# Loads of the prologue issued in turn, and the routing part's order of zeroed-tile matmuls and VectorE work, in a vision-transformer layer kernel

**Profiler page.** One profiled execution on the slowest core, in us unless ns is written; L12 is line 12 of the kernel. 1 busy time (PEld: TensorE's weight loads), 2 busy tenths in 40 slices (PEclk: granted clock), 3 DMA queues, 4 the chain that ended last, 5 costly groups with the idle time before them and its releaser, 6 DMA issues.

```text
span 296.7 us, 8987 instructions
## 1 busy us (share of the span) xinstructions
PE 281.9 (95%) x3286; PEld 234.6 (79%) x3286; DVE 221.5 (75%) x547; ACT 135.6 (46%) x324; POOL 156.1 (53%) x206
## 2 busy tenths in 40 slices
PE   8979799999999999999999999996989999999996
PEld 4658779899898989898989887862567888888875
DVE  0254939798897979797979796947499877777773
ACT  1103344746455455646464725313375565555330
POOL 0222421726364555546271725220689898898990
PEclk9999999999999999999999999998699999999999
DMA  6679320404030120303000000010021222222212
GB/s 195 219 286 416 95 94 1 117 3 116 4 94 26 25 94 12 107 2 118 23 3 25 2 24 3 6 37 0 12 50 50 70 68 61 67 64 68 57 52 62
DMA packets 13579, 20.98 MB, mean 71 GB/s; under 512 B 4154, under 2 KB 10886, under 8 KB 13282
## 3 DMA queue, kind: packets, MB, share of 16 engines
q1 hardware_dynamic: 10104, 17.56, 18.4%
q0 software_dynamic: 2160, 2.39, 3.5%
q10 hardware_dynamic: 1274, 0.48, 0.7%
HBM read 16.09 MB, written 4.31 MB: 69 GB/s over the span
## 4 chain that ended last, share of the span: by engine, by line
PE 66%; DVE 14%; ACT 12%; issue 5%; POOL 1%; ACTq 1%; DVEq 0%; POOLq 0%
PE work_ps L664 14%; PE turn_ps L914 6%; PE score_ps L900 6%; PE work_ps L761 6%; PE att_ps L914 6%; PE work_ps L900 5%; ACT k_x L526 5%; PE work_ps L681 4%; PE work_ps L702 3%; PE score_ps L651 3%; PE att_ps L753 3%; DVE xs L990 2%; DVE prob L1014 2%; DVE row_max L1009 2%; PE turn_ps L737 2%
## 5 line engine op out<-in xcount | busy, mean ns | idle before, releaser
L408 POOL TENSOR_TENSOR prob<-prob,inv_sum 128x444 f32<-128x444 f32 x32 | 29.8, 932 | 74.4 <-DVE inv_sum L1026 74.4
L664 PE MATMUL work_ps<-early 128*111 128x192 f32 x264 | 47.2, 328 | 0.0
L664 PEld LDWEIGHTS work_ps<-early 128*111 128x111 f32 x264 | 42.5, 178 | 0.9 <-DVE h L944 0.3
L531 ACT ACTIVATE prob<-prob 128x444 f32<-128x444 f32 x32 | 18.3, 573 | 50.2 <-DVE prob L1014 50.2
L474 POOL DMA_INDIRECT staged<-h_rows,row_i x27 | 34.1, 1262 | 7.3 <-issue 6.0
L1206 DVE TENSOR_TENSOR early<-hid,early 128x333 f16<-128x333 f32 x54 | 33.1, 613 | 1.9
L1204 DVE CAST early<-hid 128x333 f16<-128x333 f32 x54 | 21.1, 391 | 16.2 <-ACT hid L628 15.0
L702 PE MATMUL work_ps<-qkv_hl,xn_room 128*128 128x192 f16 x320 | 30.1, 246 | 0.2 <-DVE v_bd L999 0.2
L914 PE MATMUL turn_ps<-w_hl,early 128*128 x252 | 25.6, 246 | 2.0 <-DVE staged L1212 1.1
L702 PEld LDWEIGHTS work_ps<-qkv_hl,xn_room 128*128 128x128 f16 x320 | 26.1, 98 | 1.5 <-DVE v_bd L999 0.4
L970 DVE TENSOR_SCALAR xn<-h,mean_var,rstd 111x192 f32<-111x192 f32 x44 | 23.8, 581 | 2.5 <-POOL rstd L401 2.5
(11 more groups left out here) (129 smaller groups left out, 545.6 us busy)
## 6 DMA issues: line engine op xcount, KB each, us to landing
early<-in_x SPq DMA_DIRECT2D x10, 666.0 KB, 4.3
staged<-in_w SPq DMA_DIRECT2D x1, 2304.0 KB
out<-staged SPq DMA_DIRECT2D x75, 30.0 KB
staged<-in_w SPq DMA_DIRECT2D x1, 1728.0 KB
h_rows<-h SPq DMA_DIRECT2D x10, 144.0 KB
early<-in_tok_w SPq DMA_DIRECT2D x2, 288.0 KB, 3.6
early<-in_w_in SPq DMA_DIRECT2D x1, 576.0 KB, 8.5
staged<-h_rows,row_i POOLq DMA_INDIRECT x27, 3.6
```

The costliest lines, as they stand in the source:

```text
L408: pool.tensor_tensor(pr, pr, inv_sum[i % 2][:].unsqueeze(2).broadcast_to([128, HEADS, TOK]), ALU.mult).then_inc(prob_ready, 1)
L664: mm = pe.matmul(work_ps[2][0:TT, t * DIM:(t + 1) * DIM], x_sb[n % 2][:, t, k, :], tok_w_sb[:, k, :], start=(k == 0), stop=(k == PK - 1))
```

**Old kernel.**

| what | value |
|---|---|
| median of 3 runs | 300.56 us (299.96 to 300.77) |
| profiled execution, its own time | 298.87 us |
| span of its trace | 296.7 us |
| TensorE matmul busy | 281.9 us (95%) |
| VectorE busy | 221.5 us (75%) |
| ScalarE busy | 135.6 us (46%) |
| GpSimd busy | 156.1 us (53%) |
| shares of the chain that ended last | PE 66%, DVE 14%, ACT 12%, issue 5% |

**Computes.**

```python
h = tok(x, W, b, cls, pos)                 # patches @ W + b, class token, positions: [64, 37, 192]
w1 = w_in + 8.0 * (B_in @ A_in)            # LoRA folded into the weights; w_out likewise
h = h + attn(layernorm(h))                 # 12 heads
xn = layernorm(h)
scores = softmax(mean(xn, axis=1) @ Wg.T)  # [64, 3]
sel = argmax(scores)                       # one expert for each image
y = gelu(xn @ W1[sel] + b1[sel]) @ W2[sel] + b2[sel]
out = h + y * scores[sel]
```

**Change tried.** In the prologue the embedding weights and the first patches are loaded whole, in one transfer each, where there were five transfers; the input weights are issued when both have landed, the second patches when the input weights have, and ScalarE's loads but the first wait for the first two as well. The embedding waits for both loads at once. The seven zeroed-tile matmuls ahead of the embedding and the three within it go; the four behind it become ten. VectorE folds the LoRA product into the second half of the input weights after the first group's statistics, and normalises ahead of the first low half of the weights.

In the routing part the fillings of zeroed-tile matmuls become 8, 6 and 6, where they were 4, none and 8. VectorE's low halves of the last group (`low_halves2(NG - 1)`) and the table of the blocks' experts move behind the table of sources and the gate; the engines wait for the sources alone before they load them into registers, and for the experts later.

```diff
--- before.py
+++ after.py
@@ -198,8 +198,6 @@
         h_slot = staged[0:SR, 0:STILES * DIM].rearrange("p (t d) -> p t d", d=DIM)
 
         first_loaded = sem("first_loaded")
-        second_loaded = sem("second_loaded")
-        third_loaded = sem("third_loaded")
         w_in_loaded = sem("w_in_loaded")
         x_loaded = [sem(f"x_loaded{i}") for i in range(2)]
         embed_loaded = sem("embed_loaded")
@@ -330,17 +328,17 @@
         @block.sync
         def _(sp):
 
-            for half, loaded in ((slice(0, PK // 2), first_loaded), (slice(PK // 2, PK), second_loaded)):
-                sp.dma_start(tok_w_sb[:, half, :], tok_w[:, half, :]).then_inc(loaded, 16)
-                sp.dma_start(x_sb[0][:, 0, half, :], x[0][:, 0, half, :]).then_inc(loaded, 16)
-            sp.dma_start(x_sb[0][:, 1, :, :], x[0][:, 1, :, :]).then_inc(third_loaded, 16)
+            sp.dma_start(tok_w_sb[:], tok_w).then_inc(first_loaded, 16)
+            sp.dma_start(x_sb[0][:], x[0]).then_inc(first_loaded, 16)
+            sp.wait_ge(first_loaded, 32)
             sp.dma_start(w_in_sb[:], w_in).then_inc(w_in_loaded, 16)
-            sp.wait_ge(first_loaded, 32)
+            sp.wait_ge(w_in_loaded, 16)
             sp.dma_start(x_sb[1][:], x[1]).then_inc(x_loaded[1], 16)
             for dst, src in ((w_out_sb, w_out), (lora_out_sb, lora_out), (v_bias_sb, v_bias)):
                 sp.dma_start(dst[:], src).then_inc(lora_out_loaded, 16)
 
             sp.wait_ge(embedded, TILES)
+            sp.wait_ge(x_loaded[1], 16)
             sp.dma_start(x_sb[0][:], x[2]).then_inc(x_loaded[0], 16)
             for dst, src in ((w1_sb, w1), (w2_sb, w2)):
                 sp.dma_start(dst[:], src).then_inc(expert_loaded, 16)
@@ -457,13 +455,14 @@
             pool.wait_ge(qkv_low, 2)
             pool.memset(hid_hl[:, :, :, :, BW:HW].rearrange("p b k m t -> p (b k m) t"), 0.0).then_inc(hid_padded, 1)
 
-            pool.wait_ge(sources_ready, 2)
+            pool.wait_ge(sources_ready, 1)
             pool.wait_ge(xt_high[1], NG)
-            pool.wait_ge(xt_low[1], 2 * NG)
             source_regs = [pool.alloc_register(f"pool_source{i}") for i in range(OWN)]
 
             for j in range(2):
-                for k, start_at in enumerate(sources(pool, source_regs, j * BI + 2 * OWN)):
+                starts = sources(pool, source_regs, j * BI + 2 * OWN)
+                pool.wait_ge(xt_low[1], 2 * NG)
+                for k, start_at in enumerate(starts):
                     to = j * BI + 2 * OWN + k
                     pool.tensor_tensor(x_sorted[:, :, to * TOK:(to + 1) * TOK], xs[:, :, at(start_at, TOK)],
                                        one[:].unsqueeze(2).broadcast_to([128, 3, TOK]), ALU.mult)\
@@ -476,6 +475,7 @@
                                         bounds_check=ROWS - 1, oob_is_err=True).then_inc(h_gathered[t % GATHERS], 16)
 
             expert_regs = [pool.alloc_register(f"pool_expert{i}") for i in range(BLOCKS)]
+            pool.wait_ge(sources_ready, 2)
             e = experts(pool, expert_regs, 0)
             pool.wait_ge(rows_ready, 3)
             pool.wait_ge(h_stored, 16 * H_STORES)
@@ -497,6 +497,7 @@
         @block.scalar
         def _(act):
             act.dma_start(lora_in_sb[:], lora_in).then_inc(lora_loaded, 16)
+            act.wait_ge(first_loaded, 32)
             for dst, src in ((row_add_sb, row_add), (pos_sb, pos_rows)):
                 act.dma_start(dst[:], src).then_inc(embed_loaded, 16)
             for dst, src in ((ident32_sb, ident32), (q_bias_sb, q_bias), (k_bias_sb, k_bias), (k_sel_sb, k_sel),
@@ -608,13 +609,15 @@
             act.wait_ge(zeroed, ZEROED)
             act.activation(gelu_warm[:], neg_half[:], ACT.Gelu)
 
-            act.wait_ge(sources_ready, 2)
-            act.wait_ge(xt_low[1], 2 * NG)
+            act.wait_ge(sources_ready, 1)
             source_regs = [act.alloc_register(f"act_source{i}") for i in range(TI)]
 
             def sort(slots):
 
-                for to, start_at in zip(slots, sources(act, source_regs, slots[0])):
+                starts = sources(act, source_regs, slots[0])
+                if slots[0] == 0:
+                    act.wait_ge(xt_low[1], 2 * NG)
+                for to, start_at in zip(slots, starts):
                     act.activation(x_sorted[:, :, to * TOK:(to + 1) * TOK], xs[:, :, at(start_at, TOK)], ACT.Copy)\
                         .then_inc(sorted_act, 1)
 
@@ -629,6 +632,7 @@
                                scale=1.0 / SPLIT).then_inc(gelu_done, 1)
 
             expert_regs = [act.alloc_register(f"act_expert{i}") for i in range(BLOCKS)]
+            act.wait_ge(sources_ready, 2)
             e = experts(act, expert_regs, 0)
             for j in range(BLOCKS):
                 for m in range(FM):
@@ -654,13 +658,9 @@
 
                 if n > 0 and t == 0:
                     pe.wait_ge(x_loaded[n % 2], 16 * ((n + 1) // 2))
-                if n == 0 and t == 1:
-                    pe.wait_ge(third_loaded, 16)
+                if n == 0 and t == 0:
+                    pe.wait_ge(first_loaded, 32)
                 for k in chunks:
-                    if n == 0 and t == 0 and k == PK // 2:
-                        keep_busy(3, turn_ps)
-                    if n == 0 and t == 0 and k % (PK // 2) == 0:
-                        pe.wait_ge((first_loaded, second_loaded)[k > 0], 32)
                     mm = pe.matmul(work_ps[2][0:TT, t * DIM:(t + 1) * DIM], x_sb[n % 2][:, t, k, :],
                                    tok_w_sb[:, k, :], start=(k == 0), stop=(k == PK - 1))
                 if PK - 1 in chunks:
@@ -836,10 +836,9 @@
                     pe.matmul(lora_ps[2 * kc + s][:, 0:288], lora_in_sb[:, kc * 128:(kc + 1) * 128],
                               lora_in_sb[:, 256 + s * 288:256 + (s + 1) * 288], start=True, stop=True)\
                         .then_inc(lora_done, 1)
-            keep_busy(7, turn_ps)
             embed(0, 0)
             embed(0, 1)
-            keep_busy(4, turn_ps)
+            keep_busy(10, turn_ps)
             pe.wait_ge(h_ready, 1)
             embed(1, 0, range(PK // 2))
             pe.wait_ge(attn_loaded, 16 * ATTN_LOADS)
@@ -877,18 +876,19 @@
             pe.matmul(att_ps[0:IMAGES, 0:EXPERTS], order_sb[:, 0:IMAGES], chosen[:], start=True, stop=True)
             pe.matmul(att_ps[0:IMAGES, EXPERTS:2 * EXPERTS], order_sb[:, IMAGES:2 * IMAGES], chosen[:],
                       start=True, stop=True).then_inc(ranked, 1)
-            keep_busy(4)
+            keep_busy(8)
 
             pe.wait_ge(taken_ready, 1)
             pe.matmul(turn_ps[0:1, 0:SLOTS], row_index_sb[:, 0:1], taken[:, 0, :], start=True, stop=True)\
                 .then_inc(sources_spread, 1)
+            keep_busy(6)
             pe.wait_ge(taken_ready, 2)
             pe.matmul(work_ps[2][0:1, 2 * SLOTS:3 * SLOTS], ones_sb[:, 0:1], taken[:, 0, :], start=True, stop=True)
             pe.matmul(work_ps[2][0:1, 3 * SLOTS:4 * SLOTS], row_index_sb[:, SR:], taken[:, 0, :], start=True, stop=True)
             pe.matmul(work_ps[2][0:SR, 0:SLOTS], row_index_sb[:, 0:SR], taken[:, 0, :], start=True, stop=True)
             pe.matmul(work_ps[2][0:SR, SLOTS:2 * SLOTS], ones_sb[:], taken[:, 1, :], start=True, stop=True)\
                 .then_inc(rows_spread, 1)
-            keep_busy(8)
+            keep_busy(6)
 
             def hidden(j, e, m):
                 if j > 0:
@@ -1080,25 +1080,28 @@
 
             dve.memset(filler[:], 0.0).then_inc(filler_ready, 1)
             dve.memset(start[:, 0:1], 0.0).then_inc(start_zeroed, 1)
-            dve.wait_ge(w_in_loaded, 16)
-            for kc in range(2):
+            def full_rows(kc):
                 for s in range(2):
                     dve.wait_ge(lora_done, 2 * kc + s + 1)
                     w = w_in_sb[:, kc, s * 288:(s + 1) * 288]
                     dve.scalar_tensor_tensor(out=w, in0=lora_ps[2 * kc + s][:, 0:288], scalar=LORA, in1=w,
                                              op0=ALU.mult, op1=ALU.add).then_inc(qkv_full, 1)
+
+            dve.wait_ge(w_in_loaded, 16)
+            full_rows(0)
             dve.wait_ge(pos_added, 1)
             add_positions(0)
             moments(0, 0)
             aggregate(0, 0)
+            full_rows(1)
 
             def qkv_low_half(kc):
                 dve.wait_ge(qkv_high, kc + 1)
                 dve.scalar_tensor_tensor(out=qkv_hl[:, 1, kc, :], in0=w_in_sb[:, kc, :], scalar=SPLIT,
                                          in1=qkv_hl[:, 0, kc, :], op0=ALU.mult, op1=ALU.subtract).then_inc(qkv_low, 1)
 
+            norm(0, 0)
             qkv_low_half(0)
-            norm(0, 0)
             qkv_low_half(1)
             low_halves(0)
             dve.wait_ge(out_lora_done, 1)
@@ -1156,12 +1159,9 @@
             dve.tensor_scalar(taken[:, 0, :], steps_sb[:, ROUND + BLOCKS:ROUND + BLOCKS + SLOTS], place[:], None, ALU.is_equal)\
                 .then_inc(taken_ready, 1)
 
-            dve.wait_ge(xt_high[1], NG)
```

(8 more changed lines are left out.)

**Forecast.** TensorE was taken to bound the kernel in the prologue and after the routing, where its work waits behind zeroed-tile matmuls. 300.56 - 2.1 (prologue) - 2.1 (routing) = 296.4 us; predicted 296.3 us, range 294.3 to 298.6.

**After the run.** New time over old: 0.9766, so faster.

The change made the kernel faster: 293.12 us (292.68 to 293.28, four runs) against 300.66 us for the kernel before (299.96 to 300.92, four runs), a ratio of 0.9766 with a 95% interval of 0.9733 to 0.9799. (Against the median of 29 further executions of the kernel before, 300.23 us, the gain is 7.1 us.) The profiled execution took 292.68 us, its span is 290.9 us.

A forecast was written before the change was run, and what follows sets the result against it.

The forecast's parts named there:

- The prologue's gain, put at 2.1 us: Prologue: without the zeroed-tile matmuls the embedding, partly at half rate, ends near 13.6 instead of 15.69 us, gaining 2.1 us.
- The rival: Prologue: serial loads each still take 8.5 us, second embedding 8 us late, 306 us in all; chance of slower 0.06.
- The routing part's gain, put at 2.1 us: Routing: filled gaps hold the upper clock; VectorE's first half of the hidden rows starts near 211.8 instead of 213.91 us.
- VectorE sorts and writes the row tables 0.6 us later.: Routing: this VectorE delay of 0.6 us puts its first half of the hidden rows near 211.8 us, limiting the gain to 2.1.

**Why the prediction had the right sign and too small a gain.**

The main cause of the measured 7.5 us is the placing of the zeroed-tile matmuls, not the loads and not VectorE's order. With the prologue's part and the routing part's fillings, but VectorE's routing order as before, the kernel took 293.19 us, as with the whole change (293.12 us); with the whole change but the loads as before it took 292.45 us. The routing part's fillings alone brought 4.3 us (295.94 us) and held the granted clock at 1.000 in nine of ten executions; the prologue's part brought 2.75 us more. In the prologue the zeroed-tile matmuls were not taken out alone: VectorE's new order there went with them in every run that took them out.

**The prologue's gain, put at 2.1 us, had the right mechanism, and its size came out partly by luck.** The forecast was that TensorE still runs at half rate there, so that taking out 3.75 us of zeroed-tile matmuls gives back only part of them, 2.1 us by the end of the embedding. It did run so (24 embedding matmuls in 6.47 us, 0.27 us each, against 0.163 us later), but the embedding ends at 14.05 instead of 15.69 us, a gain of 1.64 us and 0.45 us later than forecast, since the rate rose later: at 0.33 and 0.163 us a matmul, an estimate, fifteen of the 24 ran at the lower rate, where twelve were forecast. What makes up for it was not forecast. The first group's scores end 2.00 us earlier (26.70 instead of 28.70 us): behind the embedding GpSimd's first step of the normalisation takes 0.20 us where it took 0.61. VectorE's new order puts another of its steps beside it, but that this is the reason was not tested. The routing part begins 2.24 us earlier; where the last 0.24 us arise was not followed.

**The loads in turn neither paid nor did harm that can be measured.** The rival was that each load in turn still takes 8.5 us, with landings at 7.6, 16.1 and 24.6 us. The chain shows transfers of 5.29, 4.41 and 5.65 us that end at 6.52, 10.95 and 16.62 us: the first two in time, the third with a wait of 0.55 us. Issued behind the first loads and not beside them, the weight load took 4.4 us from issue to landing, where it took 8.5. The Trainium skill (DMA: Bandwidth & Descriptors, Bandwidth) asks for transfers of at least 1 MiB to reach 75% of the peak; here five became two of 576 and 666 KB, still below that, and with the five put back the time was 292.45 us, so no run shows a gain from it.

**The routing part's gain, put at 2.1 us, was the term that was mis-sized: by the two traces it came to 3.4 us, and 5.3 us of the measured gain are not the prologue's** (7.54 less 2.24). The mechanism was as forecast: a gap without work lets the clock fall, and filling the gap holds it. In the trace before, TensorE had 0.30 us of work between 203.75 and 206.72 us, the granted clock fell to 0.50 (1.2 GHz), and the small matmuls and the last filling of eight then took 1.69 and 3.52 us; with the gaps filled it stayed at 1.00 (2.4 GHz), and they took 0.92 and 1.40 us, the filling being six. With the fillings alone the kernel took 295.94 us, 4.3 us less than before, its first expert matmuls at 208.96 instead of 211.93 us. Two steps made the term too small:

- *"VectorE sorts and writes the row tables 0.6 us later."* It did not. Counted from the start of the routing part, its first sorting copy starts when it did before (after 6.28 us, 6.27 before), and its last table 0.1 us earlier, since the last three of its six sorting copies took 0.43 us, where they took 0.70. VectorE's first half of the hidden rows so came 3.0 us earlier on that count, not 2.1.
- *The profiled execution of the kernel before was taken for the typical one.* It took 298.87 us, the median was 300.56: the table of times had the gap of 1.7 us, and it went unread. In 29 further executions the mean granted clock went from 0.994 to 0.977 and the span from 296.2 to 299.5 us; with the fillings alone, in the nine executions with the clock at 1.000, the span stayed within 293.1 to 294.5 us. So the change also takes away long executions that the one trace does not show: 1.35 us of the 7.54 lie between medians and profiled executions (the median lies 1.79 us above the profiled time before, 0.44 us after). How much of TensorE's time is at the lower clock explains only part of the spread: nineteen of the 29 have 0.988 or 0.989, as the profiled execution has, and spans of 296.2 to 298.6 us. What else differs between them stays open. The Trainium skill (TensorE: Matmul & The Clock Gate, Part 1) says of the start of a kernel that the number of matmuls at the lower rate varies from run to run. These executions show a like variation, in the mean granted clock, from a stretch late in the kernel.

The sum: 2.24 us ahead of the routing part, 3.37 in it, and 0.19 behind it as the remainder, make the 5.8 us by which the span fell; 0.39 us lie outside the spans of the two profiled executions; 1.35 us are the medians. The 0.39 us go with VectorE's order in the routing part: every execution of the three kernels that have it took 1.76 to 1.87 us more than its span, every recorded one of the others 2.11 to 2.25 us. Why is not shown.

**VectorE's order in the routing part adds nothing that can be measured to the whole.** Alone it gave 2.9 us, which looks like much. But alone it leaves TensorE a shorter time without work (a wait of 0.93 instead of 1.92 us ahead of the small matmuls), and nine of ten executions then have a mean clock of 0.994, where before most had 0.989 or 0.977. Where the fillings hold the clock already, putting the old order back cost 0.07 us, within the spread. The prologue's part alone gave 4.2 us, but only 2.75 us on top of the fillings. So fillings, order and prologue alone gave 4.3, 2.9 and 4.2 us, 11.4 in sum, and together 7.5: they overlap. That they overlap on the stretch at the lower clock fits the granted clock, which was 1.000 in every execution of the kernels that have the prologue's part and the fillings together.

What stays open: with only the last filling cut from eight to two the kernel took 296.82 us. That filling both stood in front of the expert matmuls and ran at half rate; the clock still fell in all ten executions, and this run does not tell how much of the filling's cost is which. Nor was it tried whether the last filling is needed at all once the gaps ahead of it are filled.

**What to carry to other kernels.**

Where the granted clock falls within a trace, look at several executions, not at one: if the profiled time lies beside the median by nearly as much as the gain in question, that execution is not a typical one, and a change that removes the slow stretch can gain more, or less, than the one trace shows. Parts of a change that all shorten such a stretch must be tested with the stretch already gone; alone, each takes credit for it. In this kernel zeroed-tile matmuls held the clock where TensorE would wait for small steps of another engine, but ahead of work whose operands were there they delayed it: first place them in the gaps, then try whether those at the end are still needed.

**What the runs showed of the hardware that was not expected.**

- A stretch at the lower clock came at different places of an unchanged part of the program: with only the prologue changed, the routing part beginning 2.35 us earlier, the fall came later in it in the profiled execution, with the last filling at 2.52 instead of 3.53 us. Whether the earlier start did that, or the difference from execution to execution, is not shown.
- At the start of the kernel the windows give a granted clock of 1.00, but zeroed-tile matmuls took 0.44 us each up to 10.75 us and 0.22 us from 12.10 us on: that the engine is at the lower rate there is seen in the durations alone.
- VectorE's sorting copies took 0.18 to 0.41 us for the same shape. After the change the last three, which start from 206.81 us on, took 0.43 us together, when GpSimd's copies had ended at 206.66 us; before, with GpSimd copying beside them, three took 0.70 and 0.78 us. That the two engines hinder each other is read from these rows and was not tested.
